# A decayed graph sum with layer norm: two of four column chunks finished early, the other two alternating at the end

### Which function is being tuned?

```python
def _L0_gnn_ref(input, adj, weight, bias):      # input 4096x64, adj 4096x4096, MAX_NEIGH = 100, DECAY = 0.5
    support = input @ weight
    mask = (adj != 0).astype(support.dtype)
    rank = jnp.cumsum(mask, axis=1)
    deg = rank[:, -1:]
    k = jnp.minimum(deg, float(MAX_NEIGH))
    pos = rank - (deg - k)
    w = mask * jnp.where(pos > 0, DECAY ** (k - pos), 0.0)
    out = w @ support + bias
    return out
x = _layernorm(x + _L0_gnn_ref(x, adj, L0_gnn_weight, L0_gnn_bias), axis=-1)    # eps 1e-05
```

### What does the change do?

Steps: after one round of all four chunks, chunks 0 and 1 each take one step of every three, and chunks 2 and 3 share the third; chunks 0 and 1 end at steps 97 and 98, and the last 33 steps alternate between chunks 2 and 3. The copy, transposes, squares, sum of squares (chunk 1) and scaling (chunk 0) of the first two chunks are placed between the steps 102 to 118, and the scaling of chunk 1 stands where that of chunk 0 stood. After the loop, two chunks are left. Epsilon is added as a 65th column of the squares, and the division by 64 is a scale of the squaring, so that the sum is the variance. At the end ACT scales half of chunk 2, and DVE chunk 3 and the other half of chunk 2. The diff's core:

```diff
-    for n in range(4):
-        take(0, 1, 2, 3)
-    other = 0
+    take(0, 1, 2, 3)
+    other = 2
     while left[0] >= 0:
-        take(0, 1 + other % 3, 1 + (other + 1) % 3)
-        other += 2
-    while other % 3:
-        take(1 + other % 3)
-        other += 1
-    while left[1] >= 0:
-        take(1, 2, 3)
+        take(0, 1, other)
+        other = 5 - other
+    while left[2] >= 0 or left[3] >= 0:
+        take(2 if left[2] >= left[3] else 3)
     assert left == [-1] * 4
     return steps
 def _pieces(steps):
-    sizes = [2, 2] + [4] * ((steps - 4 - 48) // 4) + [2] * 16 + [1] * 12
+    sizes = [2, 2] + [4] * 21 + [2] * 14 + [1] * 12
...
-    COPY0, TURN0, SQUARE0 = 106, 110, 113
+    COPY, TURN, SQUARE, SUM1, NORM0 = (102, 106), (106, 110), (109, 113), 116, 118
...
-    assert final == [100, 129, 130, 131]
+    assert final == [97, 98, 130, 131]
...
-        sq = sb("sq", [P, TILES, D], fp32)
+        sq = sb("sq", [P, TILES, D + 1], fp32)
...
-            for n, c in enumerate((0, 3, 2)):
+            for n, c in enumerate((0, 1, 3)):
...
-            gp.memset(eps[:], 4 * EPS).then_inc(mhalf_done, 1)
+            gp.memset(sq[:, TC:2 * TC, D], EPS).then_inc(mhalf_done, 1)
+            gp.memset(sq[:, 2 * TC:, D], 4 * EPS).then_inc(mhalf_done, 1)
...
-            gp.tensor_scalar(var[:, tiles], ss[:, tiles], 1.0 / D, EPS, ALU.mult, ALU.add).then_inc(varied_pool, 1)
-            pool.wait_ge(varied_pool, 2)
-            gp.tensor_tensor(rstd[:, tiles], var[:, tiles], mhalf[:], ALU.pow).then_inc(powered, 1)
+            gp.tensor_tensor(rstd[:, tiles], ss[:, tiles], mhalf[:], ALU.pow).then_inc(powered, 1)
...
-                if s == TURN0:
-                    turn(0)
+                if s in TURN:
+                    turn(TURN.index(s))
             count(STEPS - 1)
             product(STEPS - 3)
             product(STEPS - 2)
             product(STEPS - 1)
-            turn(1)
             turn(2)
             turn(3)
...
-                nc.scalar.activation(sq[:, c * TC:(c + 1) * TC, :].rearrange("p (n h) d -> p n h d", h=2), h_ps[c],
-                                     ACT.Square).then_inc(squared, 1)
+                nc.scalar.activation(sq[:, c * TC:(c + 1) * TC, 0:D].rearrange("p (n h) d -> p n h d", h=2), h_ps[c],
+                                     ACT.Square, scale=(1.0, 0.125, 0.25, 0.25)[c]).then_inc(squared, 1)
             for s in range(1, STEPS):
                 weigh(s)
-                if s == SQUARE0:
-                    square(0)
-            for c in range(1, 3):
-                act.wait_ge(multiplied, final[c] + 1)
-                nc.scalar.activation(hT[:, c], sums[:, c], ACT.Identity, bias=bias_c[:, 0:1]).then_inc(copied_act, 1)
-            for c in range(1, CH):
+                if s in SQUARE:
+                    square(SQUARE.index(s))
+            act.wait_ge(multiplied, final[2] + 1)
+            nc.scalar.activation(hT[:, 2], sums[:, 2], ACT.Identity, bias=bias_c[:, 0:1]).then_inc(copied_act, 1)
+            for c in range(2, CH):
                 square(c)
             act.wait_ge(summed, 3)
-            act.wait_ge(mhalf_done, 2)
-            nc.scalar.activation(root[:], ss[:, 2 * TC:], ACT.Sqrt, scale=4.0 / D, bias=eps[:, 0:1]).then_inc(rooted, 1)
-            act.wait_ge(powered, 2)
-            for n in range(TC // 2):
+            nc.scalar.activation(root[:], ss[:, 2 * TC:], ACT.Sqrt).then_inc(rooted, 1)
+            act.wait_ge(stepped, 4)
+            for n in range(TC // 4):
                 for h in range(2):
-                    r = TC + 2 * n + h
-                    nc.scalar.activation(y[:, 1, h, n, :], h_ps[1][:, n, h], ACT.Copy,
+                    r = 2 * TC + 2 * n + h
+                    nc.scalar.activation(y[:, 2, h, n, :], h_ps[2][:, n, h], ACT.Copy,
                                          scale=rstd[:, r:r + 1]).then_inc(normed_act, 1)
-            act.wait_ge(normed_act, TC)
-            act.dma_start(out_rows[:, :, TC // 2:TC, :], y[:, 1]).then_inc(out_done, 16)
+            act.wait_ge(normed_act, TC // 2)
+            act.wait_ge(normed, 4)
+            act.dma_start(out_rows[:, :, TC:3 * TC // 2, :], y[:, 2]).then_inc(out_done, 16)
...
+                if c == 1:
+                    dve.wait_ge(mhalf_done, 3)
...
-            def norm(c):
-                tiles = slice(c * TC, (c + 1) * TC)
-                if c == 0:
-                    dve.wait_ge(powered, 1)
+            def norm(c, lo):
+                if c < 2:
+                    dve.wait_ge(powered, c + 1)
                 dve.wait_ge(turned, c + 1)
-                v.tensor_tensor(y[:, c].rearrange("p h r d -> p r h d"),
-                                h_ps[c],
-                                rstd[:, tiles].rearrange("p (r h) -> p r h", h=2)[:, :, :, None].broadcast_to(
-                                    [P, TC // 2, 2, D]), ALU.mult).then_inc(normed, 1)
+                v.tensor_tensor(y[:, c, :, lo:].rearrange("p h r d -> p r h d"),
+                                h_ps[c][:, lo:],
+                                rstd[:, c * TC + 2 * lo:(c + 1) * TC].rearrange("p (r h) -> p r h", h=2)[:, :, :, None].broadcast_to(
+                                    [P, TC // 2 - lo, 2, D]), ALU.mult).then_inc(normed, 1)
...
-                if s == COPY0:
-                    copy(0)
+                if s in COPY:
+                    copy(COPY.index(s))
+                if s == SUM1:
+                    sum_squares(1)
+                if s == NORM0:
+                    norm(0, 0)
             for s in range(SINGLES, STEPS):
                 mark(s, 1)
                 carry(s)
-            norm(0)
+            norm(1, 0)
             dve.wait_ge(counted, STEPS)
             v.tensor_scalar(weights[(STEPS - 1) % WRING][:, H:], bits[:, (STEPS - 1) % 2, H:], start[:, 0:1], 0.0, ALU.add,
                             ALU.max).then_inc(weighed_dve, 1)
             copy(3)
-            for c in range(1, CH):
+            for c in range(2, CH):
                 sum_squares(c)
             tiles = slice(2 * TC, 4 * TC)
             dve.wait_ge(summed, 3)
-            v.tensor_scalar(var[:, tiles], ss[:, tiles], 4.0 / D, 4 * EPS, ALU.mult, ALU.add).then_inc(stepped, 1)
-            dve.wait_ge(stepped, 1)
-            v.reciprocal(inverse[:], var[:, tiles]).then_inc(stepped, 1)
+            v.reciprocal(inverse[:], ss[:, tiles]).then_inc(stepped, 1)
             dve.wait_ge(rooted, 1)
             v.reciprocal(half[:], root[:]).then_inc(stepped, 1)
-            dve.wait_ge(stepped, 2)
+            dve.wait_ge(stepped, 1)
             v.tensor_tensor(other[:], root[:], inverse[:], ALU.mult).then_inc(stepped, 1)
+            dve.wait_ge(stepped, 3)
+            v.tensor_tensor(rstd[:, tiles], other[:], half[:], ALU.add).then_inc(stepped, 1)
             dve.wait_ge(stepped, 4)
-            v.tensor_tensor(rstd[:, tiles], other[:], half[:], ALU.add).then_inc(stepped, 1)
-            dve.wait_ge(stepped, 5)
-            norm(3)
-            norm(2)
+            norm(3, 0)
+            dve.wait_ge(normed_act, TC // 2)
+            norm(2, TC // 4)
```

More of the change, by code:

```diff
@@ L133, in gnn_decay_resnorm_kernel @@
         start = sb("start", [P, 1], fp32)
-        sq = sb("sq", [P, TILES, D], fp32)
+        sq = sb("sq", [P, TILES, D + 1], fp32)
         ss = sb("ss", [P, TILES], fp32)
-        var = sb("var", [P, TILES], fp32)
+        var = sb("var", [P, TC], fp32)
         mhalf = sb("mhalf", [P, TC], fp32)
-        eps = sb("eps", [P, 1], fp32)
         root = sb("root", [P, 2 * TC], fp32)
@@ L242, in _ @@
                              pattern=[[-1, P]], channel_multiplier=1).then_inc(ident_done, 1)
-            pool.wait_ge(mhalf_done, 2)
+            pool.wait_ge(mhalf_done, 1)
             pool.wait_ge(squared, 1)
@@ L314, in turn @@
             def turn(c):
-                if c in (1, 2):
-                    pe.wait_ge(copied_act, c)
+                if c == 2:
+                    pe.wait_ge(copied_act, 1)
                 else:
-                    pe.wait_ge(copied, 1 if c == 0 else 2)
+                    pe.wait_ge(copied, min(c, 2) + 1)
                 for n in range(TC // 2):
@@ L494, in _ @@
                 n = s // 2
[L495 to L502, removed]
+                if 4 <= n < 7:
+                    for m in range(2 * (n - 4), min(2 * (n - 4) + 2, 5)):
+                        split_step(1, m)
+                if 7 <= n < 12:
+                    split_step(2, n - 7)
+                if 12 <= n < 17:
+                    split_step(3, n - 12)
+                if 17 <= n < 22:
+                    split_step(4, n - 17)
                 if s == 24:
                     dve.wait_ge(bias_out, 1)
-                if s == COPY0:
-                    copy(0)
+                if s in COPY:
[4 more added lines that the diff above has]
+                    norm(0, 0)
             for s in range(SINGLES, STEPS):
```

### What does the profiler show before the change?

One profiled execution on the slowest core, in us unless ns is written; L12 is line 12 of the kernel. 1 busy time (PEld: TensorE's weight loads), 2 busy tenths in 40 slices (PEclk: granted clock), 3 DMA queues, 4 the chain that ended last, 5 costly groups with the idle time before them and its releaser, 6 DMA issues.

```text
span 180.9 us, 3792 instructions
## 1 busy us (share of the span) xinstructions
PE 165.1 (91%) x1400; PEld 83.4 (46%) x1400; DVE 147.6 (82%) x247; ACT 152.4 (84%) x155; POOL 14.9 (8%) x34
## 2 busy tenths in 40 slices
PE   7979969999999999999999999999989899999930
PEld 2765634534354455555444444455434354454420
DVE  4796979897999789988877777998868778998782
ACT  3279966969699699999989988899978779999953
POOL 6000000000000000000000000000000005980040
PEclk9999999999999999999999999999999999999996
DMA  5999999999999999999999999999999999996105
GB/s 181 421 440 427 435 424 427 433 417 435 424 422 431 424 427 424 435 415 427 435 417 438 420 431 404 422 422 420 417 420 417 426 416 411 405 409 252 62 0 174
DMA packets 8738, 70.04 MB, mean 387 GB/s; under 512 B 913, under 2 KB 1937, under 8 KB 3857
## 3 DMA queue, kind: packets, MB, share of 16 engines
q1 hardware_dynamic: 8448, 69.55, 92.2%
q10 hardware_dynamic: 272, 0.26, 0.4%
HBM read 68.76 MB, written 1.05 MB: 386 GB/s over the span
## 4 chain that ended last, share of the span: by engine, by line
DMA 46%; PE 39%; DVE 6%; issue 2%; ACT 2%; SPq 2%; POOLq 1%; POOL 0%; DVEq 0%
DMA adj_sb<-in_adj_dram 46%; PE sums L310 21%; PE bits L291 14%; DVE marks L431 4%; PE sums L274 4%; ACT y L407 1%; DVE marks L439 1%; POOLq L104 1%; SPq L201 1%; ACT weights L373 1%; DVE ss L478 0%; ACT sq L388 0%; PE sums L320 0%; DVE rest L452 0%; SPq L196 0%
## 5 line engine op out<-in xcount | busy, mean ns | idle before, releaser
L373 ACT ACTIVATE weights<-bits,start 128x1024 int16<-128x1024 f32 x128 | 138.6, 1111 | 15.9 <-PE bits L291 14.6
L310 PE MATMUL sums<-weights,parts 128*64 128x512 bf16 x792 | 107.5, 379 | 0.0
L431 DVE TENSOR_SCALAR marks<-adj_sb 128x2048 bf16<-128x2048 f32 (+1 forms) x70 | 78.6, 1123 | 12.0 <-issue 10.8
L291 PE MATMUL bits<-marks,rule 128*64 128x512 bf16 x528 | 79.7, 381 | 7.2 <-DVE marks L439 5.5
L310 PEld LDWEIGHTS sums<-weights,parts 128*64 128x64 bf16 x792 | 45.9, 110 | 39.5
L439 DVE TENSOR_SCALAR marks<-weights 1x1024 int16<-1x1024 int16 x128 | 49.9, 417 | 12.4 <-ACT weights L373 4.5
L291 PEld LDWEIGHTS bits<-marks,rule 128*64 128x64 bf16 x528 | 28.5, 110 | 43.9 <-DVE marks L439 16.1
L249 POOL TENSOR_TENSOR sq<-sq 128x256 f32<-128x256 f32 (+5 forms) x6 | 6.5, 1084 | 147.7 <-ACT sq L388 147.3
L274 PE MATMUL sums<-xT_sb,centre 128*64 128x512 f32 x16 | 7.5, 1029 | 0.0
L362 ACT ACTIVATE support<-sums,scale 128x512 f32<-128x512 f32 x4 | 2.7, 687 | 5.5 <-PE sums L268 5.5
L326 PE MATMUL bits<-warm 128*128 128x512 bf16 x12 | 5.3, 632 | 1.2 <-DVE warm L455 1.2
(11 more groups left out here) (53 smaller groups left out, 28.6 us busy)
## 6 DMA issues: line engine op xcount, KB each, us to landing
adj_sb<-in_adj_dram SPq DMA_DIRECT2D x20, 2048.0 KB, 20.1
adj_sb<-in_adj_dram SPq DMA_DIRECT2D x18, 1024.0 KB, 21.6
adj_sb<-in_adj_dram SPq DMA_DIRECT2D x12, 512.0 KB, 19.6
out_dram<-y SPq DMA_DIRECT2D x3, 256.0 KB, 2.2
xT_sb<-in_xwb_dram SPq DMA_DIRECT2D x1, 571.5 KB, 5.7
xT_sb<-in_xwb_dram SPq DMA_DIRECT2D x1, 526.0 KB, 3.9
last_sb<-in_adj_last_dram SPq DMA_DIRECT2D x1, 512.0 KB, 4.7
out_dram<-y ACTq DMA_DIRECT2D x1, 256.0 KB, 2.7
```

Of the source, the lines that this page charges most:

```text
L291: last = mm(bits[rows, s % 2, lo:lo + H], rule[:, rows], marks[s // 2 % MRING][:, m:m + H], start=True, stop=True)
L310: last = mm(sums[h * D:(h + 1) * D, c], parts[:, k, u, a], w[:, h * H:(h + 1) * H], start=(b == NB - 1 and a == 0), stop=(b == 0 and a == ...
L373: nc.scalar.activation(weights[s % WRING][:, 0:width], bits[:, s % 2, 0:width], ACT.Relu, bias=b0[:, 0:1]).then_inc(weighed, 1)
L431: v.tensor_scalar(marks[s // 2 % MRING][:, lo:lo + size * C], adj_sb[:, slot:slot + size].rearrange("p s e -> p (s e)"), 0.0, None, ALU.no ...
```

### How fast was the old version?

| what | before |
|---|---|
| time, median of 3 runs (lowest to highest) | 182.46 us (182.3 to 182.55) |
| the profiled execution's own time | 182.67 us |
| its span | 180.9 us |
| busy PE, ACT, DVE | 165.1 us (91%), 152.4 us (84%), 147.6 us (82%) |
| granted TensorE clock, 0 to 176 us | 1.00 |
| adjacency queue's share of the 16 DMA engines | 92.2% |
| DMA share, 160 to 164 us and 164 to 168 us | 1.03 and 0.41 |
| ACT weights of a full step (1024 columns), each | 1.11 us |
| ACT squares of a chunk, each | 0.60 us |
| chain that ended last: DMA, PE, DVE | 46%, 39%, 6% |

### What was expected?

Load was taken to bound the loop to about 150 us, then ACT, gapless from 153 us, its end hanging on ACT, PE and data alike. Loop 2.0 to 3.2 us later, less 0.9, likeliest 1.8 slower: 184.2 us, range 181.4 to 185.4.

### Did it help?

The edit cost 0.61% of the run time.

| what | before | after |
|---|---|---|
| time, median of 6 runs (lowest to highest) | 182.46 us (182.3 to 182.55) | 183.49 us (183.32 to 183.92) |
| ratio to before, 95% interval | | 1.0061 (1.005 to 1.0072) |
| the profiled execution's span | 180.9 us | 181.7 us |
| marks of step 104 / 112 / 120 / 131 start | 134.99 / 145.60 / 155.20 / 168.20 us | 135.43 / 146.12 / 157.37 / 170.12 us |
| the last three steps' products start | 169.92 us | 171.83 us |

The change makes the kernel 1.03 us slower. The products of the last three steps are one uninterrupted group of 18 matmuls on PE; their start is a mark for the end of the loop. The loop ends 1.91 us later, and what follows it is 1.11 us shorter: 0.80 us net, the difference of the spans.

The account below looks back on a forecast made before the run.

Parts of the forecast that it names:

- What bounds the loop: Loop up to about 150 us: load sets the pace, a pair of marks every 2.48 us, DVE waiting 0.40 us for data.
- The round and the pairs: Last 33 steps: carry to same chunk's next carry 2.27 us; pairs 2.3 and 2.7 us in turn, no slack against 2.48 us.
- What each piece of inserted work costs: In the loop: copy, sum, scaling, two transposings, squaring cost 0.3 to 0.7 us each; lag 3 to 3.7 us by step 120.
- What the last 12 steps win back: Single steps at the loop's end: 1.14 us a step against a load of 1.24 win back 0.5 to 1 us.
- The loop's end: End of the loop: comes 2.0 to 3.2 us later, after the lag and what the single steps win back.
- What the change takes off behind the loop: Behind the loop: 0.9 us less, from one sum of squares fewer (about 0.5 us shows) and half of ACT's scalings.
- The other side: Whole kernel: waits overlap, backlog is caught up by step 131, the 0.9 us shows whole: 181.5 us; faster at all, chance 0.28.

### Why was the prediction right in direction and too high in size?

**The main cause.** The kernel became 1.03 us slower (182.46 to 183.49 us) because the last 33 steps alternate between two chunks, so that the running count a step needs comes from two steps back instead of three, and the finishing work put between these steps finds no slack. The proof is the kernel with the whole change in which a carry (the copying of the running count into the marks) reads the weights of three steps back, so that its sums are others: it took 181.3 us, 2.2 us less than the change, with all work in the same places. In the profile of the change DVE waits 4.6 us between 129 and 157 us for ACT's weights ahead of carries, and nothing for data; before, it stood idle 4.4 us ahead of the marks, until the data had landed, and did not wait for weights. That makes the loop about 2 us longer (1.91 us in the two traces), and the shorter finish gives back 1.11 us of it.

**What bounds the loop: right for the kernel before.** The prediction said that the load sets the pace up to 150 us, a pair of steps every 2.48 us with 0.40 us of idle DVE time. So it is: the marks of the pairs from 145.60 to 150.59 us start 0.08 us behind their data, 2.49 us apart. With the change that idle time is gone.

**The round and the pairs: right.** It put the way from one carry over count and weights to the chunk's next carry at 2.27 us; between two carries of one chunk near the loop's end (167.50 and 169.78 us) it measures 2.28 us. It put pairs at 2.3 and 2.7 us in turn; the trace has 2.33 and 2.69 us (marks at 141.10, 143.43 and 146.12 us). For single steps it gave 1.14 us; from 158.71 to 170.12 us ten of them take 1.141 us each.

**What each piece of inserted work costs: the step that was mis-sized.** The prediction put six pieces into the loop (a second copy, a sum, a scaling, two transposings and a second squaring), gave each 0.3 to 0.7 us, which adds up to 1.8 to 4.2 us, and took 3 to 3.7 us as the lag at step 120, without a reason for the upper part. Measured is 157.37 - 155.20 = 2.17 us: 0.36 us for each of the six, at the low end, or 0.27 us for each of the eight pieces that stand between these steps with the first chunk's copy and squaring. The first copy shows how: its pair is 0.44 us late at step 104, and at step 106 only 0.08 us are left (137.55 against 137.47 us), as the late pair is followed by a short one of 2.12 us, whose two carries follow each other without a wait (0.88 us for both). So a piece falls in part into the time in which DVE would wait for weights anyway. The work counts only because of the order: with the count from three steps back it cost the loop nothing (in the traces the last products started 0.25 us earlier than before the change), while under the alternating order the second chunk's work added 1.1 us to the 0.8 us that the order cost with the first chunk's work alone (the kernel with the new order and the old finish of chunk 1 took 183.44 us). What the order costs with no work between the steps stays open.

**What the last 12 steps win back: too high.** Forecast 0.5 to 1 us; the lag falls from 2.17 us at step 120 to 170.12 - 168.20 = 1.92 us at step 131, which is 0.25 us. The sum set 1.14 us against the load's 1.24 us for all 12 steps; but the kernel before ran its first six single steps at 1.12 us itself and met the load's pace only from about 162 us on.

**The loop's end.** Forecast 2.0 to 3.2 us later, measured 1.91 us in the traces and 2.14 us by the medians. That this lies so near the forecast is in part luck: the lag was put about 1 us too high, and what the last steps win back 0.25 to 0.75 us too high, and the two errors work against each other.

**What the change takes off behind the loop: right in sign, a little low, and made up otherwise.** Forecast 0.9 us, of it 0.5 us from the sum that falls away and the rest from ACT's halved scaling. Measured 1.11 us: 0.27 us up to the end of the sums, 0.36 us from there to the issue of the last write, and 0.48 us from that issue to the end of the span, which the prediction did not have. The sums themselves take 0.46 us less (1.41 instead of 1.87 us), but they start 3.56 instead of 3.37 us after the last products' start: the squares before them start 2.93 instead of 2.73 us after it, as the first chunk left to finish now ends at step 130 and not at 129. Before, three writes were issued at the end, at 176.82, 177.42 and 177.80 us, and the last landed 2.7 us after its issue; now there are two, at 178.33 and 179.08 us, and the last lands after 2.2 us. The page "Trainium Kernel Development and Optimization" of the Trainium skill, section "Key Constraints", says that transfers issued from SP and ACT run on the same 16 DMA engines and interleave. That fits these writes, of which ACT issues the last and SP the others, but no run here changed their number or spacing alone.

**The other side.** The forecast's strongest way to a faster kernel was that the backlog is caught up by the last step and the saving shows whole, at 181.5 us. With the count from three steps back hardly any backlog arises (0.14 us at step 120), and the saving does show whole (181.3 us); with two, 1.92 us are left at the last step.

### What carries over to other kernels?

When a step needs a result of an earlier step of the same stream, add up the round over all engines and divide it by the number of steps between the two: here 2.28 us over two steps is 1.14 us a step, over three 0.76 us, against a load of 1.24 us. An order that finishes some streams early leaves fewer to alternate at the end, and so takes slack from every engine in the round just where the finishing work is to go. And a large instruction that stands in order behind a waiting one (two steps' marks behind the second carry) makes the round longer than its parts: with single marks the same change took 182.51 us and not 183.49 us.

### What was not expected of the hardware?

In the change, the write of chunk 0, issued at 157.5 us while the adjacency load still kept the DMA engines busy (DMA share 1.03 from 156 to 160 us), took 11.1 us to land, against 2.2 us for the other two writes of that queue. With the count from three steps back the same write was issued at 155.4 us and took 13.2 us, with single marks from step 100 on it was issued at 156.9 us and took 11.8 us: each time it landed at 168.5 to 168.7 us, just behind the last of the load (167.9 to 168.1 us). Nothing waited for it. A write put into the load is here not early by the time of its issue.
